# The score products of the maximum phase on 48 partitions each, two heads in a row

## The diff under test

The two score products of a step name only their own 48 partitions, in both operands, and both stand ahead of the two causal products. The banks, the waits and the number of instructions are the same.

```diff
                         for par in range(2):
-                            to = 2 * (s % 3) + par
-                            pe.matmul(psum[:, to, 0:(i + 1) * P], qst[:, j, i * P:(i + 1) * P],
-                                      kst[:, par, j // 2, 0:(i + 1) * P], start=True, stop=True)
-                            ins = pe.matmul(psum[:, to, i * P:(i + 1) * P], identb[:], causal[:], start=False, stop=True,
-                                            skip_group_check=True)
+                            rows = slice(64 * par, 64 * par + ROWS)
+                            pe.matmul(psum[:, 2 * (s % 3) + par, 0:(i + 1) * P], qst[rows, j, i * P:(i + 1) * P],
+                                      kst[rows, par, j // 2, 0:(i + 1) * P], start=True, stop=True)
+                        for par in range(2):
+                            ins = pe.matmul(psum[:, 2 * (s % 3) + par, i * P:(i + 1) * P], identb[:], causal[:], start=False,
+                                            stop=True, skip_group_check=True)
                         ins.then_inc(*mx_mm.up(1))
```

## What the kernel has to compute

```python
att = jnp.einsum('bhgtd,bhsd->bhgts', qg, k) * scale
att = jnp.where(causal[None, None, None, :, :], att, -jnp.inf)
att = jax.nn.softmax(att, axis=-1)
out = jnp.einsum('bhgts,bhsd->bhgtd', att, v)
...
x = x + _layernorm(_L0_attn_ref(_layernorm(x)), ...)   # attention
x = x + _layernorm(_L0_ffn_ref(_layernorm(x)), ...)    # gate, up and down products
x = x + _layernorm(_L1_attn_ref(_layernorm(x)), ...)   # time mixing
x = x + _layernorm(_L1_ffn_ref(_layernorm(x)), ...)    # 32 experts, 6 for each token
```

## Baseline

| | |
|---|---|
| time, median of 3 runs | 1204.46 us (1197.09 to 1210.17) |
| profiled execution: its own time, its span | 1199.77 us, 1198.0 us |
| TensorE matmul busy in the span | 825.7 us (69%), 4364 matmuls |
| VectorE busy in the span | 692.4 us (58%) |
| score products of the maximum phase (L685) | 512, busy 119.1 us, 305 ns each |
| causal products (L687) | 512, busy 99.3 us, 222 ns each |
| first phase, 48 to 96 us | TensorE 30.96 us busy, VectorE 45.04 us |
| second phase, gate and up pieces, 215 to 235 us | TensorE 20.00 us busy, VectorE 13.66 us, granted clock 1.00 |

### Profiler output for the unedited kernel

One profiled execution on the slowest core, in us unless ns is written; L12 is line 12 of the kernel. 1 busy time (PEld: TensorE's weight loads), 2 busy tenths in 40 slices (PEclk: granted clock), 3 DMA queues, 4 the chain that ended last, 5 costly groups with the idle time before them and its releaser, 6 DMA issues. The chain is left out here.

```text
span 1198.0 us, 12343 instructions
## 1 busy us (share of the span) xinstructions
PE 825.7 (69%) x4364; PEld 463.9 (39%) x4364; DVE 692.4 (58%) x1392; ACT 365.8 (31%) x571; POOL 416.4 (35%) x507
## 2 busy tenths in 40 slices
PE   5266855988889788797978879677773358507820
PEld 2132323453346434443564444236332136305610
DVE  6393034797664789676558885744525842503426
ACT  2004820206822230483304128620310211203412
POOL 1002500206723136375211636721163112263743
PEclk9697986999999899898989999889886669658975
DMA  2793123000013101001120000020610000007875
GB/s 70 253 302 116 45 87 84 1 3 20 36 56 95 57 21 68 15 35 47 60 76 18 25 9 28 36 66 18 249 36 0 1 0 1 20 15 218 190 192 192
DMA packets 75686, 85.70 MB, mean 72 GB/s; under 512 B 15301, under 2 KB 60352, under 8 KB 75620
## 3 DMA queue, kind: packets, MB, share of 16 engines
q1 hardware_dynamic: 66568, 76.98, 20.2%
q0 software_dynamic: 8192, 6.74, 3.0%
q10 hardware_dynamic: 864, 1.18, 0.3%
HBM read 43.10 MB, written 42.92 MB: 72 GB/s over the span
## 5 line engine op out<-in xcount | busy, mean ns | idle before, releaser
L1086 DVE TENSOR_REDUCE negmax<-psum 128x2 f32<-128x256 f32 (+3 forms) x256 | 193.4, 816 | 27.7 <-PE psum L687 26.1
L955 POOL TENSOR_SCALAR_AFFINE_SELECT probs<-probs 128x256 f32<-128x256 f32 x256 | 143.1, 584 | 170.2 <-ACT probs L841 167.8
L841 ACT ACTIVATE probs<-psum 128x1024 f32<-128x1024 f32 x128 | 125.0, 1038 | 218.6 <-PE psum L698 217.9
L685 PE MATMUL psum<-kst,qst 128*128 128x128 bf16 (+3 forms) x512 | 119.1, 305 | 61.9 <-DMA qst<-probs 36.4
L938 POOL TENSOR_TENSOR rsB<-veB,mhalf 128x4 f32<-128x4 f32 (+1 forms) x32 | 27.4, 856 | 244.8 <-DVE veB L457 244.8
L971 POOL DMA_INDIRECT slots_d<-routed,idx x96 | 93.9, 978 | 47.6 <-issue 27.7
L718 PE MATMUL psum<-probs,vaug 128*32 128x512 f32 (+3 forms) x1024 | 86.5, 482 | 26.6 <-POOL probs L955 19.3
L687 PE MATMUL psum<-causal,identb 128*128 128x128 bf16 x512 | 99.3, 222 | 0.0
L685 PEld LDWEIGHTS psum<-kst,qst 128*128 128x128 bf16 x512 | 50.3, 99 | 123.6 <-issue 55.0
L698 PE MATMUL psum<-qst,kst 128*128 128x512 bf16 (+2 forms) x384 | 75.2, 327 | 23.8 <-ACT probs L841 14.9
L963 POOL TENSOR_TENSOR big<-big,z 128x512 f32<-128x512 f32 (+1 forms) x24 | 30.6, 1276 | 109.4 <-ACT z L827 70.4
(11 more groups left out here) (236 smaller groups left out, 1407.2 us busy)
## 6 DMA issues: line engine op xcount, KB each, us to landing
heads_d<-hout SPq DMA_DIRECT2D x32, 256.0 KB, 2.0
probs<-in_we SPq DMA_DIRECT2D x20, 384.0 KB, 6.5
acc_d<-x SPq DMA_DIRECT2D x3, 2176.0 KB, 17.1
qst<-probs SPq DMA_DIRECT2D x42, 128.0 KB
probs<-acc_d SPq DMA_DIRECT2D x7, 512.0 KB, 7.7
slots_d<-x SPq DMA_DIRECT2D x1, 3468.0 KB, 17.8
big<-slots_d SPq DMA_DIRECT2D x32, 96.4 KB, 5.2
kst<-probs SPq DMA_DIRECT2D x42, 64.0 KB
```

Source lines behind the costliest of these rows:

```text
L685: pe.matmul(psum[:, to, 0:(i + 1) * P], qst[:, j, i * P:(i + 1) * P], kst[:, par, j // 2, 0:(i + 1) * P], start=True, stop=True)
L841: act.activation(probs[:, at + par, 0:OWN], pflat[:, 1024 * par:1024 * par + OWN], ACT.Exp, scale=SCALE).then_inc(*sc_exp.up(1))
L955: pool.affine_select(out=blocks, in_=blocks, compare_op=ALU.is_ge, fill=0.0, base=0, pattern=[[0, 2], [1, P]], channel_multiplier=-1).then ...
L1086: dve.tensor_reduce(negmax[:, i, 2 * j:2 * j + 2], psum[:, to:to + 2, 0:(i + 1) * P], AX.X, ALU.max, negate=True).then_inc(*mx_rd.up(1))
```

## Measured

The edit cost 1.9% of the run time.

The changed kernel took 1228.44 us (median of 4 runs, 1217.69 to 1231.86) against 1204.45 us before: ratio 1.0187, 95% interval 1.0101 to 1.0273. It is slower by 24 us, where 1199 us was forecast. The profiled execution took 1226.11 us, its span is 1224.3 us, and the mean granted clock of TensorE fell from 0.864 to 0.818.

What follows compares the result with a forecast made beforehand. VectorE was taken to bind the maximum phases, TensorE only among gate and up products; there 18 x 0.53 gave at most 9.6 us, half taken, about 5 us off 1204.46: 1199 us, range 1190 to 1210.

Steps and rivals of the forecast that it cites:

- VectorE binds where only these products run: Maximum phases without other TensorE work: 41 reductions back to back for 30.77 us, which a faster product cannot shorten.
- The pairs run side by side: Score products of a step: the second head's runs beside the first's, on other rows of the array.
- The forecast saving of 0.53 us for each four steps: Among gate and up products: one of two score products saved per step, 0.21 + 0.16 + 0.11 + 0.05 us.
- The switch of rows: Array drains between half and all rows: 0.16 us a switch, +0.19 us in each of 72 steps; 0.12 slower by over 1%.
- the term of the sum: Six groups of four steps in each of three phases: at most 18 x 0.53 = 9.6 us saved, half taken.
- VectorE's other work in the third and fourth phase: VectorE's routing work partly holds the later two phases, one ground for taking half of 9.6 us.
- The rival's 1218 us: Kernel time if the array drains at row switches: 14 us over 72 steps; chance 0.12 of slower by over 1%.

## Afterwards

### Why the prediction was wrong

**The main cause.** The kernel became 24 us slower (1228.4 against 1204.5 us), for the larger part because with score products on 48 partitions TensorE's granted clock fell from 1.00 to 0.50 (2.4 to 1.2 GHz) in the late stretches of the maximum phases (steps 24 to 63 of the second to fourth phase, behind the last gate and up piece), where TensorE has little slack. In the profiled execution it fell in two of three, and they grew from 31.3 and 31.8 us to 37.0 and 42.6 us: 16.5 of the 26.3 us between the spans. With one more full-row product in each step of these stretches the clock stayed at 1.00 and the two took 34.0 us each: 11.6 us came back although TensorE had more to do. The whole kernel then took 1211.3 us; the rest of that gain lies outside the late stretches and is not traced to the clock.

**VectorE binds where only these products run: right before, wrong after.** The prediction read that 41 reductions ran back to back for 30.77 us and took the stretch as fixed by VectorE, and it held no term for a loss there. This is the step that failed. It holds for a faster product, but the down products lie in that stretch too, not these products alone, and I never asked what it would take at the half clock. At 0.50, 12 steps took 12.3 us (from the reduction at 255.06 us to the one at 267.38 us); in the run with the added products, at 1.00, they took 9.5 us. The first phase had 0.94 before and 0.50 after and grew by only 1.1 us, as it has no down products: there the statement was right even at half the clock.

**The pairs run side by side: right.** Two products of 384 columns were over in 0.34 us, where one took 0.33. The forecast saving of 0.53 us for each four steps agrees with the sum below.

**The switch of rows: a rival in the prediction, and real, but mis-sized.** Going from half rows to all rows or back was priced at 0.16 us, the tail of a product, and left out of the sum. It measured 0.105 us: with the 48 partitions alone, in the old order, 16 switches made four steps 6.87 us long in place of 5.19. For the change, 8 x 0.105 - 0.53 = +0.31 us for each four steps, and 5.50 us was measured. So the term of the sum had the wrong sign: -5 us forecast (half of 9.6 us, which is 18 x 0.53 = 9.5), about +2 us measured in the stretches with gate and up pieces. VectorE's other work in the third and fourth phase hid most of the rest, as forecast. What shows in the trace is a weight load that does not start until the product before it is through: for a pair of 512 columns behind the fp32 products, load and product both began at 224.21 us; for the same product before the change, on full rows like its predecessor, the load began at 222.57 us and the product at 223.00 us. The Trainium skill, page "TensorEngine Tiling (Array Packing)", section "Key Properties", says that a change of the tiling mode, not of the tile alone, drains TensorE. The traces agree: each change costs some 0.1 us, and pairs in one mode cost none. The rival's 1218 us was on the right side, but with 0.105 us its own sum gives 72 x (2 x 0.105 - 0.13) = 5.8 us, and most of the loss (16 of 26 us) came by another way than it named.

**The clock: not in the prediction at all.** No row of the kernel before showed a late stretch below 1.00, and I took that for given. With all products of the phase on one half of the rows TensorE was busy for 3.70 of the first 4 us of the first phase and for 44.4 of 50 us in it, and the clock stayed at 0.50 throughout; the kernel before, with full rows, was busy for 3.74 of the first 4 us, and towards their end the clock rose from 0.50 to 1.00. "TensorE: Matmul & The Clock Gate" in the Trainium skill, Part 1, section "What's actually happening", ties the clock to how busy TensorE has been. These two runs do not follow from that alone: they were equally busy, and what differed was the rows that the products used.

**The order.** The new order alone, on 128 partitions, took 1203.1 us against 1203.8: no part of the loss. Nor is the pairing a part: with the 48 partitions in the old order, where nothing runs side by side, the kernel took 1355.5 us.

**What stays open.** Why the clock fell in the second and third late stretch and not in the fourth. Whether a mask also on half rows, which would leave the pairs but take the switches out of a step, gains anything: it wasn't tried, and half-row products by themselves left the clock down. Of the 26.3 us between the spans, 9.1 us lie outside the maximum phases and were not traced to a cause. The 4.9 us behind the fourth phase may be chance: that part took 490.3 to 497.9 us in the profiled executions of all seven kernels, and 494.1 us in the one with all products on one half, whose span was 57 us longer than before. The 3.5 us between the second and third phase recur: 148.1 and 148.2 us in the two kernels with full-row products only, 150.4 to 152.2 us in the five with half-row products.

### What to carry to other kernels

A product cut to part of the array's rows is not the same product for less: count the switches against full-row products (about 0.1 us each here) before counting the pairs' saving, estimated at 0.05 us for 128 columns and 0.21 us for 512 from the time that such a product held the array. And when a change makes TensorE's work smaller, look at the granted clock of each stretch, and ask for each one what it would take at half that clock, even where TensorE does not bind. A phase may stand it (first phase, +1.1 us) or not (late stretches, +5.7 and +10.8 us).

### What was not expected of the hardware

- With half-row products alone TensorE's granted clock stayed at 0.50 for a whole phase, busy for 44.4 of 50 us, with no switches and no pairs. With full-row products in the same places it rose to 1.00 some 4 us into the phase, and had 0.94 from 50 to 100 us.
- With steps of one full-row product, a half-row pair and two causal products the clock held 1.00 in the late stretches, entered at 1.00 (three of three), and did not rise in the first phase, entered at 0.50 (60.5 of 68 us busy, 0.50 throughout). The late stretches also hold down products, on full rows, and the first phase has none; which of the two differences counts was not tested.
- The change from half-row to full-row products and back cost 0.105 us a time at 2.4 GHz and 0.11 us at 1.2 GHz (a product of 512 columns started 0.54 us ahead of the next, where the columns need 0.43), so it did not scale with the clock.
